# A transformer block in float32: the first group's scores without the stack, LN1 ahead in the prologue, and weight splitting moved to GpSimd

## The chip, the cores and the metric

The kernel runs on one NeuronCore of one Trainium2 chip. The metric is device microseconds of one execution; the median of 3 runs is 912.12 us (911.6 to 913.35). Engines: PE (TensorE), DVE (VectorE), ACT (ScalarE), POOL (GpSimd); SP issues most DMAs.

## The reference, cut to what matters

Input x is 32 x 256 tokens of width 256; adj is a boolean mask of 32 x 256 x 256; 8 heads of width 32; the inner width of the MLP is 1024; everything is float32.

```python
nx = layernorm(x, ln1_g, ln1_b)
q, k, v = nx @ Wq + bq, nx @ Wk + bk, nx @ Wv + bv      # 8 heads of 32
scores = where(adj, q @ k.T / sqrt(32), -1e9)
out = softmax(scores) @ v @ Wo + bo
x = x + out
nx = layernorm(x, ln2_g, ln2_b)
return x + gelu(nx @ W1 + b1) @ W2 + b2
```

## The kernel before, in words

The 32 batches are worked in 16 groups of two (512 tokens). `body(j)` is written once per engine and runs for j = 0 to 18: in body j, group j gets LN1 and its q and k projections, group j-1 its attention, group j-2 its output projection, LN2 and the first MLP product, group j-3 the second MLP product. Attention of a group is 16 steps (t); steps 0 to 7 are heads 0 to 3 of both batches (c = 0), steps 8 to 15 heads 4 to 7 (c = 1). Each engine runs its own list in a fixed order, and semaphores join the lists.

Matrix products keep float32's precision by splitting each operand into a high part (rounded to float32r) and the rest, and adding three products (`three`, L332). The gains of the layer norms are multiplied into the weights, and their offsets are turned into additions to the biases by products with one column (`beta_product`, L320). A weight is split in two: ACT rounds the high part (`round_weight`, L535 to L543), DVE subtracts for the low part of Wq, Wk and Wv (L668), POOL for W1, Wo and W2 (L881, L943, L888).

For scores, the high and low parts of q and of k lie in `proj` with a head in 32 rows. Four combinations of high and low are brought under one another, so that one product over 128 rows adds all four: this is `stack`, filled by DMAs inside the core. `stack_head` (L240) issues one DMA per head group g and combination r, 16 for one c. SP issues them in `fill_stack`; in body 0 ACT issues 8 of them. `scores(a, t)` (L349) then needs two products for a step, one for each 128 queries. They alternate between two PSUM banks. Behind them: `maxima` (DVE, L693), `exps` (ACT, L555), `invert` (DVE, L699), `scale_probs` (POOL, L903), `turn` (PE transposes, L364), copies (ACT L565, DVE L707), `values` (PE, L381).

On SP's queue a body has this order: x of the next group for LN1, store, load of `x_mid` (x for the residual, to which POOL adds bo, L908), first stack, store, load of the other `x_mid` half, second stack, mask of the next group.

In body 0 PE does Wq's and Wk's offsets, the transposes of LN1, projections QK0 and QK1 (c = 0: q and k), Wv's offset, QK2 and QK3 (c = 1), then the offsets with Wo and W1 (L506, L320), then the scores of steps 0 and 1.

Of the kernel before, what the change touches and what calls it, by code (L numbers as in the profile page):

```python
# [11 lines left out]
P = 128  # L12
# [17 lines left out]


STEPS = 16
# [4 lines left out]
HID_LO_BY_DVE = (1, 4, 7)  # L37

# [41 lines left out]
def gnn_block(nc, x, adj, columns, bo_row, b2_row, wq, wk, wv, wo, w1, w2, out):  # L80
# [20 lines left out]
    with ExitStack() as ctx:  # L101
# [61 lines left out]
        def chunks_in(place, count):  # L163
# [3 lines left out]
            "wq": chunks_in(probs[:, 2], KC), "wk": chunks_in(probs[:, 3], KC), "wv": chunks_in(probs[:, 1], KC),  # L167
            "wo": hidden[:, 2].rearrange("p (c n) -> p c n", c=KC), "w1": chunks_in(probs_t[:, 4:8], KC),
        }
        raw_w2 = [x_mid[:, 1], chunks_in(hidden[:, 0:2], FC // 2)]  # L170
        gained_w1 = chunks_in(probs_t[:, 0:4], KC)
# [65 lines left out]
        def stack_head(engine, c, g, r):  # L237

            parts = (slice(0, 3, 2), slice(0, 4, 3), slice(1, 3, 1), slice(1, 4, 2))[r]
            engine.dma_start(stack[HD * r:HD * r + HD, :, 4 * c + g].bitcast(F32),  # L240
                             proj[HD * g:HD * g + HD, c, parts].bitcast(F32)).then_inc(stacked[2 * c + g // 2], 16)

        def of_quad(quad):

            return quad % GB, quad // GB

# [9 lines left out]
        def _(sp):  # L256
            sp.dma_start(norm1[:], x_dram[:, 0:TILES]).then_inc(x_ln1_in, 16)
            load_weight(sp, "wk", wk)
            sp.dma_start(adj_u8[:], adj_dram[:, 0:TILES]).then_inc(adj_in, 16)
            sp.dma_start(bo_all[:], bo_row.partition_broadcast(P)).then_inc(rows_in, 16)  # L260
            sp.dma_start(b2_all[:], b2_row.partition_broadcast(P)).then_inc(rows_in, 16)
            for half in range(2):
                sp.dma_start(raw_w2[half], w2.rearrange("(c p) n -> p c n", p=P)[:, FC // 2 * half:FC // 2 * (half + 1)]
                             ).then_inc(w_in["w2"], 16)

# [5 lines left out]
            def load_x_mid(j, b):  # L271

                if j == 2:
                    sp.wait_ge(w_lo_ready["w2"], 2)
# [4 lines left out]
            def fill_stack(j, c):  # L279

                wait(sp, scores_ready, STEPS * (j - 1) + 8 * (c + 1))
                wait_read(sp, j, f"QK{2 * c}")
                wait_read(sp, j, f"QK{2 * c + 1}")
                for g in range(4):
                    if j == 0 and c == 0 and g >= 2:
                        continue
                    for r in range(4):
                        stack_head(sp, c, g, r)

            def body(j):  # L290
# [3 lines left out]
                if plan.has(j, 3):  # L294
                    store(j, 0)
                if plan.has(j, 1):
# [18 lines left out]
        def _(pe):  # L315
# [11 lines left out]
            pe.wait_ge(ident_ready, 2)  # L327
# [14 lines left out]
            def scores(a, t):  # L342
                b, c = of_quad(t // 4)
                h = 4 * c + t % 4
# [77 lines left out]
            def project(j, m):  # L422
# [4 lines left out]
                if j == 0 and m < 2:  # L427
                    pe.wait_ge(w_lo_ready["wk" if m % 2 else "wq"], KC)
                wait_free(pe, j, unit)
# [36 lines left out]
            def dense_first(j, t):  # L466
# [7 lines left out]
                if plan.has(j, 0) and t in (7, 8):  # L474
                    turn_norm1(j, t - 7)
                if plan.has(j, 0) and t in (10, 11):
                    project(j, t - 10)
# [8 lines left out]

            def body(j):
                now, attends, before = plan.has(j, 0), plan.has(j, 1), plan.has(j, 2)
                if j == 1:
                    pe.wait_ge(b1_ready, 1)  # L490
                for t in range(STEPS):
                    if attends and 2 <= t + 1 < STEPS:
                        scores(j - 1, t + 1)
                    if j == 0 and t == 11:
# [7 lines left out]
                if j == 0:  # L502
                    pe.wait_ge(w_in["wo"], 16)
                    pe.wait_ge(bv_spread, 1)
                    for k in range(KC):
                        last = pe.matmul(pt_bank[1][:, 0:H], bv_wide[:, k, :], raw["wo"][:, k, :],  # L506
                                         start=(k == 0), stop=(k == KC - 1))
                    last.then_inc(bo_mm, 1)
                    beta_product(dense[2], "w1", 0, BE2, b1_mm)
                for f in range(FC):  # L510
# [8 lines left out]
                    if now and f in (3, 5):  # L519
# [5 lines left out]
        def _(act):  # L525
            act.dma_start(cols[:], columns).then_inc(cols_in, 16)
            for name, w in (("wq", wq), ("wv", wv), ("wo", wo), ("w1", w1)):
                load_weight(act, name, w)

            def round_weight(name):  # L530

                if name == "w2":
                    act.wait_ge(w_in[name], 2 * 16)
                    for half in range(2):
                        nc.scalar.copy(split[name][0][:, FC // 2 * half:FC // 2 * (half + 1)], raw_w2[half]  # L535
                                       ).then_inc(w_hi_ready[name], 1)
                    return
                act.wait_ge(w_in[name], 16)
                if name not in gain:
                    nc.scalar.copy(split[name][0][:], raw[name]).then_inc(w_hi_ready[name], 1)  # L540
                    return
# [5 lines left out]
            act.wait_ge(cols_in, 16)  # L547
            round_weight("wq")
# [10 lines left out]
            def copy_turned(j, t):  # L559
# [4 lines left out]
                wait(act, pv_done, QUADS * a + t // 4 - 1)  # L564
                nc.scalar.copy(probs_t[:, t % 8, :], pt_bank[t % 2][:]).then_inc(pt_by_act, 1)  # L565
# [21 lines left out]
            def split_proj(j, m):  # L587
                unit = f"QK{m}"
                wait_filled(act, j, unit)
                if m % 2 == 0:  # L590
                    wait(act, stacked[m], 16 * STACK_DMAS * j)
                    wait(act, stacked[m + 1], 16 * STACK_DMAS * j)
# [20 lines left out]
            def body(j):  # L613
# [3 lines left out]
                for t in range(STEPS):  # L617
# [8 lines left out]
                    if now and t in (8, 9):  # L626
                        split_norm1(j, t - 8)
                    if now and t in (11, 12):
                        split_proj(j, t - 11)
                    if j == 0 and t == 12:  # L630
                        round_weight("wv")

                        wait_read(act, j, "QK0")
                        wait_read(act, j, "QK1")
                        for g in (2, 3):
                            for r in range(4):
                                stack_head(act, 0, g, r)
                    if now and t == 15:
# [5 lines left out]
                if now:  # L644
                    split_proj(j, 3)
                if j == 0:
                    round_weight("w1")
                    round_weight("wo")
                    round_weight("w2")
# [13 lines left out]
        def _(dve):  # L663
# [37 lines left out]
            def copy_turned(j, t):  # L701
# [4 lines left out]
                wait(dve, pv_done, QUADS * a + t // 4 - 1)  # L706
                nc.vector.tensor_copy(probs_t[:, t % 8, :], pt_bank[t % 2][:]).then_inc(pt_by_dve, 1)  # L707
# [41 lines left out]
            def ln2_normalise(j, b):  # L749
                if j == 2 and b == 0:  # L750
                    dve.wait_ge(w_lo_ready["w2"], 4)
# [28 lines left out]
            def body(j):  # L780
                now, attends, before, last = (plan.has(j, back) for back in (0, 1, 2, 3))
                for t in range(STEPS):
# [8 lines left out]
                    if now and t in (5, 6) and j > 0:  # L791
                        ln1_normalise(j, 2 * (t - 5))
                        ln1_normalise(j, 2 * (t - 5) + 1)
# [4 lines left out]
                    if now and t in (8, 9):  # L798
                        split_norm1(j, t - 8)
                    if last and t == 9:  # L800
                        add_mlp(j, 0)
                    if now and t in (11, 12):
                        split_proj(j, t - 11)
                    if j == 0 and t == 12:
                        dve.wait_ge(bv_mm, 1)
# [5 lines left out]
                        split_weight("wv")  # L811
# [5 lines left out]
                    if now and t == 15:  # L817
# [3 lines left out]
                if now:  # L821
# [4 lines left out]
                if j == 0:  # L826
                    dve.wait_ge(rows_in, 2 * 16)
                    dve.wait_ge(bo_mm, 1)
# [159 lines left out]
```

## Time and profile before

| | us |
|---|---|
| median of 3 runs | 912.12 |
| the profiled execution | 911.44 |
| its span, first to last instruction | 909.6 |
| PE busy | 853.7 (94%) |
| DVE busy | 667.6 (73%) |
| ACT busy | 588.7 (65%) |
| POOL busy | 516.7 (57%) |

The mean granted clock is 0.989. A line number with an engine names a source line; a label in square brackets gives how long the engine was idle before the instruction and what ended it. Successive matmuls are pipelined, so that their listed lengths overlap: the distance from one start to the next is what one costs in a row of equals.

### The profile page before, as it was taken

What the parts mean: (1) busy time and instruction counts of PE and PEld (TensorE: products, weight loads), DVE (VectorE), ACT (ScalarE), POOL (GpSimd) and SP (SyncE); (2) the same over time, 40 slices, a digit from 0 to 9 for tenths busy, and PEclk for the clock granted to TensorE, in tenths of its full rate; (3) what the DMA queues carried; (4) which work ended last, traced back from release to release, by engine and by line L of the source; (5) the groups of instructions that cost most, each with busy time, mean ns of one, the idle gap of its engine ahead of it and who ended that gap; (6) DMA issues with size and microseconds to landing.
All of it is one profiled execution on the core that took longest, in us unless ns stands there. A gap on an engine that the chain in (4) does not pass through costs nothing.

```text
span 909.6 us, 19371 instructions
## 1 busy us (share of the span) xinstructions
PE 853.7 (94%) x6332; PEld 731.8 (80%) x6332; DVE 667.6 (73%) x2203; ACT 588.7 (65%) x1577; POOL 516.7 (57%) x784
## 2 busy tenths in 40 slices
PE   5677699999999999999999999999999999999988
PEld 5656588888888888888888888888888888889877
DVE  3467878696887869687786968778696877868643
ACT  2466766686766667676666866666686766668611
POOL 2456566574656657465665746565574656557532
PEclk9689999999999999999999999999999999999999
DMA  6917381635427162543716354371725437072100
GB/s 202 192 35 171 79 193 48 149 68 139 122 75 184 51 157 67 134 120 82 180 48 162 74 131 111 90 173 48 172 66 125 114 93 170 25 168 53 36 24 24
DMA packets 78211, 99.07 MB, mean 109 GB/s; under 512 B 18208, under 2 KB 45088, under 8 KB 78112
## 3 DMA queue, kind: packets, MB, share of 16 engines
q1 hardware_dynamic: 76240, 94.93, 42.7%
q10 hardware_dynamic: 1872, 2.90, 1.2%
q8 instruction: 52, 0.85, 0.4%
q14 instruction: 47, 0.39, 0.1%
HBM read 22.29 MB, written 8.39 MB: 34 GB/s over the span
## 4 chain that ended last, share of the span: by engine, by line
PE 63%; DVE 21%; issue 5%; POOL 4%; ACT 3%; DMA 2%; SPq 2%; ACTq 0%; DVEq 0%
PE dense L332 28%; PE dense L398 15%; PE pt_bank L364 8%; DVE probs L693 6%; PE pv_bank L381 5%; PE score_bank L349 4%; DVE norm L762 3%; DVE stats L746 2%; DVE hid_lo L777 2%; DVE x_mid L743 2%; POOL probs L903 2%; PE dense L409 2%; SPq L240 2%; DVE hid_hi L774 2%; POOL rstd L868 1%
## 5 line engine op out<-in xcount | busy, mean ns | idle before, releaser
L903 POOL TENSOR_SCALAR probs<-probs,row_inv 128x256 f32<-128x256 f32 x512 | 247.4, 496 | 227.4 <-DVE row_inv L699 223.9
L555 ACT ACTIVATE probs<-probs,neg_max 128x256 f32<-128x256 f32 x512 | 256.2, 504 | 56.8 <-DVE neg_max L693 56.3
L693 DVE CUSTOM_DVE_ANT_0 probs<-score_bank,mask_add 128x256 f32<-128x256 f32 x512 | 194.6, 416 | 50.3 <-PE score_bank L349 49.9
L950 POOL TENSOR_TENSOR hid_lo<-hidden,hid_hi 128x512 fp32r<-128x512 f32 x80 | 107.3, 1348 | 108.1 <-DVE hid_hi L774 108.1
L364 PE MATMUL pt_bank<-ident,probs 128*128 128x128 f32 x1024 | 158.0, 277 | 7.8 <-POOL probs L903 7.6
L398 PE MATMUL dense<-w_hi,hid_hi 128*128 128x256 f32 x512 | 153.5, 300 | 3.6 <-DVE x_mid L743 2.8
L565 ACT COPY probs_t<-pt_bank 128x512 f32<-128x512 f32 x160 | 93.7, 586 | 81.5 <-PE pt_bank L364 81.3
L398 PE MATMUL dense<-w_hi,hid_lo 128*128 128x256 f32 x512 | 143.6, 280 | 0.0
L398 PE MATMUL dense<-w_lo,hid_hi 128*128 128x256 f32 x512 | 143.4, 280 | 0.0
L364 PEld LDWEIGHTS pt_bank<-ident,probs 128*128 128x128 f32 x1024 | 118.4, 141 | 29.3 <-POOL probs L903 11.2
L774 DVE CAST hid_hi<-hidden 128x512 fp32r<-128x512 f32 x128 | 85.1, 675 | 72.9 <-ACT hidden L610 72.4
L610 ACT ACTIVATE hidden<-dense,b_col 128x512 f32<-128x512 f32 x128 | 84.9, 689 | 78.5 <-PE dense L332 77.6
L349 PE MATMUL score_bank<-stack 128*128 128x256 f32 x512 | 112.6, 302 | 9.3 <-DMA stack<-proj 8.7
L332 PE MATMUL dense<-norm_hi,w_hi 128*128 128x512 f32 x256 | 105.1, 411 | 0.9 <-DVE x_mid L770 0.9
L349 PEld LDWEIGHTS score_bank<-stack 128*128 128x128 f32 x512 | 81.1, 192 | 27.3 <-issue 14.9
L332 PE MATMUL dense<-norm_lo,w_hi 128*128 128x512 f32 x256 | 101.6, 397 | 0.0
L332 PE MATMUL dense<-norm_hi,w_lo 128*128 128x512 f32 x256 | 100.9, 394 | 0.0
L398 PEld LDWEIGHTS dense<-w_hi,hid_hi 128*128 128x128 f32 x512 | 96.7, 189 | 4.2 <-DVE x_mid L743 3.0
L555 ACT ACTIVATION_READ_ACCUMULATOR probs<-probs,neg_max 128x1 f32 x512 | 97.1, 190 | 0.0
L398 PEld LDWEIGHTS dense<-w_lo,hid_hi 128*128 128x128 f32 x512 | 96.9, 189 | 0.0
L398 PEld LDWEIGHTS dense<-w_hi,hid_lo 128*128 128x128 f32 x512 | 96.5, 188 | 0.0
L381 PE MATMUL pv_bank<-probs_t,v_nat 128*32 128x256 f32 x1024 | 70.2, 392 | 8.9 <-DVE probs_t L707 6.9
(95 smaller groups left out, 1688.7 us busy)
## 6 DMA issues: line engine op xcount, KB each, us to landing
stack<-proj SPq DMA_DIRECT2D x504, 128.0 KB, 2.5
norm<-in_x SPq DMA_DIRECT2D x16, 512.0 KB, 4.1
x_mid<-in_x SPq DMA_DIRECT2D x32, 256.0 KB, 2.8
out<-x_mid SPq DMA_DIRECT2D x32, 256.0 KB, 2.5
adj_u<-in_adj SPq DMA_DIRECT2D x16, 128.0 KB, 2.6
probs_t<-in_w ACTq DMA_DIRECT2D x1, 1024.0 KB, 12.3
stack<-proj ACTq DMA_DIRECT2D x8, 128.0 KB, 4.7
x_mid<-in_w SPq DMA_DIRECT2D x1, 512.0 KB, 11.8
```

Source lines behind the costliest of these rows:

```text
L332: last = pe.matmul(bank, lhs(a, c), rhs(b, c), start=(c == 0 and n == 0), stop=(c == KC - 1 and n == 2))
L349: last = pe.matmul(score_bank[t % 2][:, S * q:S * q + S], stack[:, 0, h, S * b + P * q:S * b + P * q + P], stack[:, 1, h, S * b:S * b + S] ...
L364: last = pe.transpose(pt_bank[t % 2][:, S * k + P * q:S * k + P * q + P], probs[:, t % 4, q, P * k:P * k + P], ident[:])
L381: last = pe.matmul(pv_bank[HD * g:HD * g + HD, S * (quad % 2):S * (quad % 2) + S], v_nat[:, b, k, HD * h:HD * h + HD], probs_t[:, (4 * qua ...
L398: last = pe.matmul(bank_of(unit)[:, H * u:H * u + H], hid[a][:, piece, P * tile:P * tile + P], split["w2"][b][:, piece, :], start=(piece = ...
L555: nc.scalar.activation(probs[:, t % 4, q, :], probs[:, t % 4, q, :], ACT.Exp, bias=neg_max[:, t, q:q + 1], scale=-1.0, accum_out=row_sum[: ...
L565: nc.scalar.copy(probs_t[:, t % 8, :], pt_bank[t % 2][:]).then_inc(pt_by_act, 1)
L610: nc.scalar.activation(hidden[:, f % HIDDEN_RING, :], bank_of(unit)[:], ACT.Gelu, bias=b1_col[:, f:f + 1], scale=1.0).then_inc(read[plan.b ...
L693: nc.vector.tensor_tensor_reduce(probs[:, t % 4, q, :], score_bank[t % 2][:, S * q:S * q + S], mask_add[:, QT * b + q, :], -SCALE, HUGE, A ...
L774: nc.vector.tensor_copy(hid_hi[:, f, :], hidden[:, f % HIDDEN_RING, :]).then_inc(hid_hi_ready, 1)
L903: last = nc.gpsimd.tensor_scalar(probs[:, t % 4, q, :], probs[:, t % 4, q, :], row_inv[:, t, q:q + 1], 1.0, ALU.mult, ALU.mult)
L950: nc.gpsimd.tensor_tensor(hid_lo[:, f, :], hidden[:, f % HIDDEN_RING, :], hid_hi[:, f, :].bitcast(F32), ALU.subtract).then_inc(hid_lo_by_p ...
```

## The change

In the first group, heads 0 to 3 are scored by products over 32 rows taken from `proj` directly: four for each 128 queries, added up in PSUM, so 8 a step instead of 2. The 16 stack DMAs of that half are no longer issued, and the counts of `stacked` take that into account. The scores of steps 0 and 1 move ahead of QK2 and QK3, whose splitting (`split_proj`) moves into body 1. ACT's rounding of QK0 in body 1 waits until the eight direct steps are done, since it overwrites `proj`.

In the prologue DVE normalises before it splits Wq, and splits Wk behind LN1's low parts. ACT begins with a copy of the bv column. PE runs 14 products of the identity ahead of the offsets, 14 behind them, 7 behind LN1's transposes and 3 ahead of the first scores (`stay_warm`). The offsets with Wo and W1 move from body 0 into step 4 of body 1 (`fold_offsets`). In body 1 LN1 comes two steps earlier, and in body 2 the projections come one step later.

The high parts of W1, Wo and W2 are rounded by POOL instead of ACT: W1 in body 0; Wo and the first half of W2 in body 1, steps 5, 8 and 11; the second half of W2 in body 2, steps 0 and 3. Before, POOL subtracted for W2 in body 1, steps 2, 5, 8 and 11. The raw weights lie in other places: W1 in `x_mid`, Wv in `probs_t`, and the second half of W2 is loaded by SP in body 1. W1 is loaded by SP's queue instead of ACT's, ahead of the rows of bo and b2.

The diff, cut to its core:

```diff
+PARTS = ((0, 2), (0, 3), (1, 2), (1, 3))
...
+        def ln1_slot(j):
+            return 5 if j == 1 else 7
+        def qk_slot(j):
+            return 11 if j == 2 else 10
...
+            of_q, of_k = PARTS[r]
+            parts = slice(of_q, of_k + 1, of_k - of_q)
...
+        def stack_count(pair, groups):
+            return 16 * STACK_DMAS * (groups - (pair < 2))
...
-                wait(sp, scores_ready, STEPS * (j - 1) + 8 * (c + 1))
+                if (j, c) == (0, 0):
+                    return
+                if (j, c) != (1, 0):
+                    wait(sp, scores_ready, STEPS * (j - 1) + 8 * (c + 1))
...
+                if j == 1:
+                    sp.wait_ge(w1_gained, KC)
+                    sp.wait_ge(b1_mm, 1)
+                    load_w2(1)
...
+            def stay_warm(count):
+                for _ in range(count):
+                    pe.matmul(score_bank[1][:, 0:P], ident[:], ident[:], start=True, stop=True)
+            pe.wait_ge(ident_ready, 2)
+            stay_warm(WARMING)
...
+                wait(pe, max_ready, 2 * (STEPS * a + t - 1))
+                if (a, c) == (0, 0):
+                    if t == 0:
+                        wait_read(pe, 0, "QK0")
+                        wait_read(pe, 0, "QK1")
+                    for q in range(QT):
+                        for r, (of_q, of_k) in enumerate(PARTS):
+                            last = pe.matmul(score_bank[t % 2][:, S * q:S * q + S],
+                                             proj[HD * g:HD * g + HD, 0, of_q, S * b + P * q:S * b + P * q + P],
+                                             proj[HD * g:HD * g + HD, 0, of_k, S * b:S * b + S], start=(r == 0),
+                                             stop=(r == 3))
+                    last.then_inc(scores_ready, 1)
+                    return
                 if t in (0, 2, 8, 10):
-                    wait(pe, stacked[h // 2], 16 * STACK_DMAS * (a + 1))
-                wait(pe, max_ready, 2 * (STEPS * a + t - 1))
+                    wait(pe, stacked[h // 2], stack_count(h // 2, a + 1))
...
+            def fold_offsets():
+                pe.wait_ge(w_in["wo"], 16)
+                pe.wait_ge(bv_spread, 1)
+                for k in range(KC):
+                    last = pe.matmul(dense[1][:, 0:H], bv_wide[:, k, :], raw["wo"][:, k, :], start=(k == 0),
+                                     stop=(k == KC - 1))
+                last.then_inc(bo_mm, 1)
+                beta_product(dense[1], "w1", H, BE2, b1_mm)
...
+                    if j == 0 and t == 12:
                         beta_product(pt_bank[0], "wv", 0, BE1, bv_mm)
+                        stay_warm(WARMING // 4)
+                        scores(0, 0)
+                        scores(0, 1)
+                    if j == 1 and t == 2:
+                        pe.wait_ge(bv_ready, 1)
+                    if j == 1 and t == 4:
+                        wait_read(pe, 0, "QK2")
+                        fold_offsets()
...
+                    if j == 0 and t == 8:
+                        stay_warm(WARMING // 2)
...
+            nc.scalar.activation(bv_col[:], cols[:, BV:BV + KC], ACT.Identity, scale=1.0)
...
+                if (j, m) == (1, 0):
+                    act.wait_ge(scores_ready, 8)
...
+                    if j == 0 and t == 9:
+                        split_weight("wk")
...
+                        maxima(0, 0)
+                        maxima(0, 1)
+                        split_weight("wv")
...
+                    if j == 1 and t == 1:
                         dve.wait_ge(bv_mm, 1)
...
-            split_weight("wq")
             for t in range(TILES):
                 ln1_normalise(0, t)
-            split_weight("wk")
+            split_weight("wq")
...
+                    nc.gpsimd.tensor_copy(split["w1"][0][:, k, :], gained_w1[:, k, :]).then_inc(w_hi_ready["w1"], 1)
...
+            def split_wo():
+                hi, lo = split["wo"]
+                pool.wait_ge(w_in["wo"], 16)
+                nc.gpsimd.tensor_copy(hi[:], raw["wo"]).then_inc(w_hi_ready["wo"], 1)
+                pool.wait_ge(w_hi_ready["wo"], 1)
+                nc.gpsimd.tensor_tensor(lo[:], raw["wo"], hi[:].bitcast(F32), ALU.subtract).then_inc(w_lo_ready["wo"], 1)
...
+                place = raw_w2[quarter // 2][:, 2 * (quarter % 2):2 * (quarter % 2) + 2]
+                pool.wait_ge(w_in["w2"], 16 * (quarter // 2 + 1))
+                nc.gpsimd.tensor_copy(hi[:, chunks], place).then_inc(w_hi_ready["w2"], 1)
+                pool.wait_ge(w_hi_ready["w2"], quarter + 1)
+                nc.gpsimd.tensor_tensor(lo[:, chunks], place, hi[:, chunks].bitcast(F32),
+                                        ALU.subtract).then_inc(w_lo_ready["w2"], 1)
...
-                    if j == 1 and t in (2, 5, 8, 11):
-                        split_w2((t - 2) // 3)
+                    if j == 1 and t == 5:
+                        split_wo()
+                    if j == 1 and t in (8, 11):
+                        split_w2((t - 8) // 3)
+                    if j == 2 and t in (0, 3):
+                        split_w2(2 + t // 3)
```

## Rows read from the trace of the kernel before

**Rows 1.** The page's first line.
```profile
span 909.6 us, 19371 instructions
```

**Rows 2.** Windows: length, busy time of each engine (instructions), granted clock, DMA share, GB/s.
```profile
36.80:79.40 42.60, 33.21 (x220) 25.84 (x221) 26.54 (x111) 27.07 (x86) 25.45 (x43) 0.83 0.43 96
79.40:116.70 37.30, 28.47 (x222) 22.90 (x222) 28.96 (x117) 26.39 (x85) 21.22 (x41) 1.00 0.53 126
116.70:164.00 47.30, 46.31 (x351) 40.42 (x351) 37.92 (x124) 33.43 (x90) 28.52 (x43) 1.00 0.42 104
```

**Rows 3.** Timeline of PE, 0 to 40: start, length, what [idle before].
```profile
6.64 3.54 PE L320 MATMUL pv_bank<-cols,probs 128*128 128x1 f32 x16 [6.64 <-DMA probs<-in_wq]
11.34 1.94 PE L409 MATMUL dense<-ident,norm 128*128 128x128 f32 x8 [1.16 <-DVE norm L762]
...
15.29 0.63 PE L332 MATMUL dense<-norm_lo,wq_hi 128*128 128x512 f32 x1
15.72 0.63 PE L332 MATMUL dense<-norm_hi,wq_lo 128*128 128x512 f32 x1
...
21.27 0.63 PE L332 MATMUL dense<-norm_hi,wk_lo 128*128 128x512 f32 x1
...
24.84 0.40 PE L332 MATMUL dense<-norm_hi,wk_hi 128*128 128x512 f32 x1
25.07 0.40 PE L332 MATMUL dense<-norm_lo,wk_hi 128*128 128x512 f32 x1
...
25.55 1.03 PE L506 MATMUL pt_bank<-hidden,bv_wide 128*128 128x256 f32 x4
26.41 3.63 PE L320 MATMUL dense<-cols,probs_t 128*128 128x1 f32 x32
36.87 1.23 PE L349 MATMUL score_bank<-stack 128*128 128x256 f32 x4 [6.83 <-DMA stack<-proj]
```

**Rows 4.** Timeline of DVE, 0 to 62.
```profile
22.65 0.75 DVE L732 SCALAR_TENSOR_TENSOR proj<-dense,qk_bias,proj 128x512 fp32r<-128x512 f32 x1 [3.52 <-ACT proj L593]
```

**Rows 5.** Timeline of SP's queue, 0 to 112.
```profile
23.50 18.03 SPq L240 DMA_DIRECT2D stack<-proj  x24
...
70.15 10.53 SPq L240 DMA_DIRECT2D stack<-proj  x16
80.72 0.59 SPq L276 DMA_DIRECT2D x_mid<-in_x  x1
```

**Rows 6.** Timeline of PE, 50 to 84.
```profile
51.41 1.94 PE L381 MATMUL pv_bank<-probs_t,v_nat 128*32 128x256 f32 x16 [1.75 <-DVE probs_t L707]
...
60.18 0.48 PE L332 MATMUL dense<-norm_hi,wq_hi 128*128 128x512 f32 x1 [2.82 <-issue]
...
73.08 1.07 PE L381 MATMUL pv_bank<-probs_t,v_nat 128*32 128x256 f32 x16 [1.03 <-ACT probs_t L565]
```

**Rows 7.** Groups by form, weight loads: instructions | busy, mean ns | idle before.
```profile
L332 PEld LDWEIGHTS dense<-norm_lo,wq_hi 128*128 128x128 f32 x4 | 1.3, 331 | 0.3
...
L349 PEld LDWEIGHTS score_bank<-stack 128*128 128x128 f32 x60 | 9.4, 189 | 2.0 <-issue 1.6
```

**Rows 8.** Groups by form, POOL.
```profile
L938 POOL TENSOR_SCALAR mask_add<-adj_u 128x1024 f32<-128x1024 uint8 x16 | 16.8, 1049 | 1.4
...
L881 POOL TENSOR_TENSOR w_lo<-probs_t,w_hi 128x1024 fp32r<-128x1024 f32 x2 | 4.7, 2345 | 14.0 <-ACT w_hi L543 14.0
...
L888 POOL TENSOR_TENSOR w_lo<-hidden,w_hi 128x512 fp32r<-128x512 f32 x2 | 2.6, 1277 | 0.0
```

**Rows 9.** Timeline of POOL, 0 to 100.
```profile
1.20 0.29 POOL L859 TENSOR_SCALAR_AFFINE_SELECT ident<-ident 128x128 f32<-128x128 f32 x1 [0.24 <-POOL ident L857]
...
84.00 1.30 POOL L908 TENSOR_TENSOR x_mid<-x_mid,bo_all 128x512 f32<-128x512 f32 x1 [4.56 <-DMA x_mid<-in_x]
85.41 2.77 POOL L903 TENSOR_SCALAR probs<-probs,row_inv 128x256 f32<-128x256 f32 x6
...
93.09 1.05 POOL L903 TENSOR_SCALAR probs<-probs,row_inv 128x256 f32<-128x256 f32 x2 [0.51 <-DVE row_inv L699]
```

More of the change, by code:

```diff
@@ L37 @@
 HID_LO_BY_DVE = (1, 4, 7)
+WARMING = 14
 class Plan:
@@ L428, in project @@
                     pe.wait_ge(w_lo_ready["wk" if m % 2 else "wq"], KC)
+                if j == 1 and m == 0:
+                    pe.wait_ge(b1_ready, 1)
                 wait_free(pe, j, unit)
@@ L473, in dense_first @@
                     turn_norm2(j, t - 5)
[L474 to L477, printed above, removed]
+                if plan.has(j, 0) and t - ln1_slot(j) in (0, 1):
+                    turn_norm1(j, t - ln1_slot(j))
+                if plan.has(j, 0) and t - qk_slot(j) in (0, 1):
+                    project(j, t - qk_slot(j))
             def dense_second(j, t, pieces):
@@ L501, in body @@
                         values(j, (t - 6) // 4)
[L502 to L509, printed above, removed]
                 for f in range(FC):
@@ L518, in body @@
                         values(j, 3)
-                    if now and f in (3, 5):
+                    if now and j > 0 and f in (3, 5):
                         scores(j, (f - 3) // 2)
@@ L526, in _ @@
             act.dma_start(cols[:], columns).then_inc(cols_in, 16)
-            for name, w in (("wq", wq), ("wv", wv), ("wo", wo), ("w1", w1)):
+            for name, w in (("wq", wq), ("wv", wv), ("wo", wo)):
                 load_weight(act, name, w)
             def round_weight(name):
[L532 to L537, printed above, removed]
                 act.wait_ge(w_in[name], 16)
-                if name not in gain:
-                    nc.scalar.copy(split[name][0][:], raw[name]).then_inc(w_hi_ready[name], 1)
-                    return
                 for k in range(KC):
@@ L625, in body @@
                         split_attn(j, (t - 7) // 4)
[L626 to L629, printed above, removed]
+                    if now and t - ln1_slot(j) in (1, 2):
+                        split_norm1(j, t - ln1_slot(j) - 1)
+                    if now and t - qk_slot(j) in (1, 2):
+                        split_proj(j, t - qk_slot(j) - 1)
                     if j == 0 and t == 12:
                         round_weight("wv")
[L633 to L638, printed above, removed]
+                    if j == 1 and t in (0, 1):
+                        split_proj(0, 2 + t)
+                    if now and j > 0 and t == 15:
                         split_proj(j, 2)
@@ L643, in body @@
                     act.wait_ge(b1_ready, 1)
-                if now:
+                if now and j > 0:
                     split_proj(j, 3)
[L646 to L649, printed above, removed]
                 if attends:
@@ L816, in body @@
                         add_mlp(j, 1)
-                    if now and t == 15:
+                    if j == 1 and t in (0, 1):
+                        split_proj(0, 2 + t)
+                    if now and j > 0 and t == 15:
                         split_proj(j, 2)
@@ L820, in body @@
                         copy_turned(j, t - 2)
-                if now:
+                    if j == 1 and t == 6:
+                        add_offsets()
+                if now and j > 0:
                     split_proj(j, 3)
```

93 lines of the change are left out of this document (48 added, 45 removed).

## The prediction

> **What bounds the kernel now.** I began with the windows by stage [rows 2]. From about 117 us on TensorE is busy 46.3 of 47.3 us at a granted clock of 1.00, and the code of those stages (groups from the third on) is the same in both kernels. So everything behind that point counts as a block of fixed length, and the change is worth what it moves the moment at which TensorE fills up. Ahead of that point there is slack: in the window from 36.8 to 79.4, which is the first group's attention, TensorE is busy 33.2 of 42.6 us with a granted clock of 0.83, and in the next one 28.5 of 37.3 us [rows 2].
>
> Next I read PE's own timeline from the start [rows 3]. The reader is to see three waits: for the first weights (6.64 us), for the normalised tokens before the transposes at 11.34, and 6.83 us in front of the first scores at 36.87, which the row puts on the transfer `stack<-proj`. The last operands of that transfer came early: the second projection's last low part is written on VectorE at 22.65 + 0.75 = 23.40 [rows 4], and at 23.50 SP begins to issue [rows 5]. So 36.87 - 23.40 = 13.5 us pass between "q and k are known" and "the first scores start", and PE fills part of this with the other projections and the offset products (25.55 to 30.04).
>
> Then SP's queue [rows 5]: one stack takes 16 issues, 10.53 us where nothing else is in the way, and the load of `x_mid` stands behind it at 80.72. POOL waits 4.56 us for that load, to 84.00, and then works without a pause through scalings and deviations to about 92.6, with its next gap before 93.09 [rows 9]. So the second stage hangs on: key projection read, 16 issues, a load, POOL. A head start in the first stage is carried through this chain unless something new on POOL eats it.
>
> **The change, part by part.** The sum is made against the profiled execution: span 909.6 us [rows 1], 911.44 us in all, so 1.8 us lie around it; the median of 912.12 is 0.7 us above that execution.
>
> *1. Up to the first scores.* TensorE's level here is seen from the spacing of equal products: 512 columns stand 0.43 us apart at 15.29 and 15.72, and 0.23 us apart at 24.84 and 25.07 [rows 3]: the levels of 1.2 and 2.4 GHz. A warming product is plain fp32: the two 256-column ones at 25.55 take 26.41 - 25.55 = 0.86 us at the high level [rows 3], so one of 128 columns 0.215 us, and 0.43 at the low one. The first 14 cost 6.0 us and can start when the identity is made, 1.20 + 0.29 = 1.5 us [rows 9]: they end at 7.5, 0.9 us after the weights had let the offset products start at 6.64. Those take 3.54 us at the low level, 1.8 at the high one; the second 14 take 3.0 or 6.0. So the transposes come at 12.3 (all high from 7.5) to 17.0 (all low); I take 13.0, near the first, because the high spacing at 24.84 also came behind products that had stood close together [rows 3]. That is 1.7 us later than 11.34. Doing LN1 before Wq's low half on VectorE ends up under these products: it gains nothing alone.
>
> From transposes to projections there are 14.86 - 11.34 = 3.5 us now (15.29 less one spacing); 8 transposes at the high level give back about 1 us, so the projections start at 15.5. Twelve products at 0.23 end at 18.3. From the last product's stream (21.27 + 0.43) to the low part at 23.40 it takes 1.7 us [rows 3, 4]; Wv's offset and three or four warming products (0.9 + 0.65 us) fit into it. First scores: 20.0 instead of 36.87, **-16.8 us**. Leaving out 16 of the stack issues, and ACT's eight, has its value in this number alone.
>
> *2. The first attention stage.* Added to PE between the first scores and the x_mid load: direct scores are 64 products for 8 steps where there were 16, 48 x 0.115 us (half of 0.23 for 256 columns) = 5.5; the other two projections, formerly hidden in the wait for the stack, 12 x 0.23 = 2.8; the folded offsets 0.86 + 3.63 = 4.5 [rows 3]. In all 12.8 us. Given back: the granted clock of 0.83 means about a third of the stage at the low level, 14 us of it, some 11 of them busy: up to 5.6 us if PE stays at the high level (the eight value products show both: 1.94 and 1.07 us [rows 6]); and 9.4 us of PE idle time [rows 2], such as the 2.82 before 60.18 [rows 6], which the added products fill in the stage's first half but not in its last. I take 5 and 5 of these. So the stage grows by 2.8 us: **+2.8**.
>
> A 32-row product is nowhere in this trace. Nearest rows: the value products, on 32-column tiles, at 1.07 / 16 = 0.067 us each [rows 6] (low end: 64 x -0.048 = -3.1 us), and a weight load that isn't hidden, 0.189 + 0.115 = 0.30 us (64 x 0.19 = +11.8 us; at the low level 0.331 + 0.215 = 0.55, +27.8 us) [rows 7]. I take 0.115, because full-height weight loads of 0.189 us mean already vanish behind products 0.115 apart. The Trainium skill ("TensorE: Matmul & The Clock Gate", Part 3, The mechanism) speaks against this: there a weight load runs beside a product in flight only where the two use different row groups, and all eight products of a direct step use one. The rows disagree for full height, where every load has the same row groups and is hidden; for 32 rows no run shows it. By that sentence the time would be that of the third rival below.
>
> *3. The weights on POOL.* W1's copies stand in the prologue: two gains and two copies at the 1.05 of the one-input row, low halves 4.7 [rows 8], 8.9 us after W1 lands, then a deviation of about one more. The first scaling stands behind them on POOL. PE wants it for the first transposes, which come after the first scores (20.0), two more projections (2.8), four direct steps (3.7) and a values' projection (1.4), at about 28 less one scaling of 1 us. So W1 may land as late as 17 without cost, and each us beyond that costs one; all that the rows say is that its offset products run without a wait at 26.41 [rows 3], which bounds this at 0 to 9. I take nothing, since W1 stands fourth on its queue and half a megabyte less is asked for beside it. Wo and the first half of W2 replace subtractions in the same stage: nothing. The second half of W2 now stands in the second stage, between scalings, in the stretch in which POOL has no pause (85.41 on): two copies of 0.5 and two subtractions of 1.28, 3.6 us [rows 8] (a copy of 512 costs 0.5 by the one-input row, 1.28 at most: 3.6 to 5.1). Gaps such as the 0.51 before 93.09 [rows 9] and the projection that is moved one slot back in that stage take up the rest: **+2.0**, with 0 and 5.1 as ends.
>
> *4. Waits that are added.* The wait for the offset of bv before the values' projection holds PE's whole queue, but VectorE needs only its place in line for it: under 1 us, inside item 2's waits. SP's second W2 load waits on things done before the transposes release the load ahead of it: nothing. SP's first stack now starts after the fourth projection, at about 27.5; 16 issues at 0.66 to 0.75 us [rows 5] end at 38 to 39.5, a landing takes up to 36.87 - (23.50 + 8 x 0.75) = 7.4 us, so the tenth step's operands are there at 40.5 to 46.9, wanted at about 44.7: 0 to 2.2 us, taken as nothing.
>
> Sum: -16.8 + 2.8 + 2.0 = -12.0; 911.44 - 12.0 = 899.4, and with the 0.7 to the median **900.0 us**.
>
> **Rivals.**
> *The clock is not given back.* The offset products (32 of one column, 3.63 us [rows 3]) now stand in the middle of the first stage. If the stage stays near 0.83, the 5 us of item 2 go: 905; with the late stack (2.2) 907, and transposes at 17.0 instead of 13.0, or W1's landing late, would take 4 more. For it: in the old stage the low level is there at 51.41, long after the high one was reached [rows 6]. Against: the added work closes just those gaps.
> *More than that is gained.* 32-row products overlap (-3.1) and POOL's pieces vanish in gaps (-2.0), and more idle time is filled: 890 to 894.
> *Direct products with their loads in the open, high level.* 0.30 us each: 900.0 + 11.8 = 911.8, no change.
> *The same at the low level* (the slower side). Place: the eight direct steps in PE's queue; price 0.55 us for each of 64 products, 900.0 + 27.8 = 928. It decides from 0.115 + 12.0 / 64 = 0.30 us per product on: above that the steps cost more than the stack's wait did.
>
> **How the numbers follow.** The forecast's own range is 893 to 904, chance 0.58; smaller gain (904 to 910, the first rival) 0.20; larger (under 893, the second) 0.08; no change (the third) 0.06; slower (the fourth) 0.08. About 0.2% (1.8 us) is what a measurement here can tell from no change. Faster: 0.58 + 0.20 + 0.08 = 0.86; same 0.06; slower 0.08. The range goes to 890 below and 909 above, which leaves out about 0.15.
>
> **What would show it.** First scores at 19 to 21 us; 256-column direct products 0.115 apart (0.3 apart would be the third rival, 0.5 the fourth); 512-column projections at 0.23 from the first one on; the x_mid load behind the second stack at 65 to 68 instead of 80.72; POOL's row-sum scalings of the second stage with two breaks of 1.8 us; and from then on the same rows as before, some 12 us earlier. A first stage longer than 47 us, or transposes after 15 us, would make the number wrong.

## The result and the profile after

The changed kernel takes 907.28 us (median of 5; 905.1 to 909.21), the one before 912.21 beside it: ratio 0.9938, interval 0.9921 to 0.9955. So 4.9 us (0.6%) came where 12.1 were forecast. The profiled execution took 907.7 us; from its page:

```profile
span 905.9 us, 19604 instructions
...
PEclk9889899999999999999999999999999999999999
```

The digits of granted clock (slices of 22.6 us) show an 8 in three slices between 23 and 113 us. The stages as windows (same columns as [rows 2]; first scores to output projection, from there to W1's first product, and the next stretch):

```profile
21.60:72.30 50.70, 46.80 (x316) 37.99 (x317) 30.60 (x127) 28.67 (x88) 25.38 (x44) 0.87 0.42 102
72.30:111.90 39.60, 31.26 (x222) 24.78 (x222) 30.23 (x117) 26.43 (x85) 24.74 (x45) 0.91 0.46 113
111.90:159.00 47.10, 46.10 (x349) 40.24 (x349) 37.74 (x124) 33.26 (x88) 28.44 (x42) 1.00 0.44 108
```

The last one is nearly as in [rows 2] (46.1 of 47.1 us busy, 46.3 of 47.3 before); so the time lies ahead of 112 us. Yet the first stage, which was 42.6 us long, is now 50.7 us long, with TensorE busy 46.8 us of it, and the granted clock has only risen from 0.83 to 0.87. TensorE's timeline (answers to [rows 3, 6]) shows where:

```profile
12.26 1.04 PE L468 MATMUL dense<-ident,norm 128*128 128x128 f32 x8
...
18.32 0.50 PE L377 MATMUL dense<-norm_hi,wk_hi 128*128 128x512 f32 x1 [1.71 <-DVE wk_lo L726]
...
21.63 1.76 PE L399 MATMUL score_bank<-proj 32*128 32x256 f32 x16
...
33.78 1.21 PE L399 MATMUL score_bank<-proj 32*128 32x256 f32 x8
...
35.88 5.17 PE L358 MATMUL dense<-cols,x_mid 128*128 128x1 f32 x32
...
41.94 2.07 PE L399 MATMUL score_bank<-proj 32*128 32x256 f32 x8
...
45.84 2.07 PE L399 MATMUL score_bank<-proj 32*128 32x256 f32 x8
...
54.72 0.40 PE L377 MATMUL dense<-norm_hi,wq_hi 128*128 128x512 f32 x1
```

Its window from 40 to 60 us:

```profile
40.00:60.00 20.00, 19.39 (x117) 15.20 (x118) 10.92 (x45) 11.14 (x36) 10.13 (x18) 0.72 0.35 97
```

The first scores start at 21.63 instead of 36.87, and the direct products cost what the forecast had for them: 16 in about 1.7 us, 0.106 each. The projection of Wk waits 1.71 us for `wk_lo`. Then the 32 one-column products of W1's offsets (L358) take 5.17 us, and the direct steps behind them 2.0 us each to the start of what follows (41.94 to 43.94) instead of 1.14 (33.78 to 34.92). That is the low level: the granted clock from 40 to 60 us is 0.72, though TensorE is busy for 19.4 of these 20 us. It lasts until about 51 us. Group 1's projections, at 60.18 before [rows 6], come at 54.72. SP's queue carries that on, against [rows 5]:

```profile
29.70 11.31 SPq L256 DMA_DIRECT2D stack<-proj  x16
...
63.04 10.37 SPq L256 DMA_DIRECT2D stack<-proj  x16
73.45 0.59 SPq L309 DMA_DIRECT2D x_mid<-in_x  x1
```

The load of `x_mid` is issued at 73.45 instead of 80.72. Of a head start of 15.2 us 7.3 are left. On POOL, behind this load (against [rows 9]):

```profile
76.80 1.30 POOL L990 TENSOR_TENSOR x_mid<-x_mid,bo_all 128x512 f32<-128x512 f32 x1 [4.44 <-DMA x_mid<-in_x]
...
79.09 0.61 POOL L968 CAST w_hi<-x_mid 128x512 fp32r<-128x512 f32 x1
79.79 1.29 POOL L970 TENSOR_TENSOR w_lo<-x_mid,w_hi 128x512 fp32r<-128x512 f32 x1
...
86.08 0.61 POOL L968 CAST w_hi<-x_mid 128x512 fp32r<-128x512 f32 x1
86.77 1.26 POOL L970 TENSOR_TENSOR w_lo<-x_mid,w_hi 128x512 fp32r<-128x512 f32 x1
...
91.20 1.05 POOL L985 TENSOR_SCALAR probs<-probs,row_inv 128x256 f32<-128x256 f32 x2 [1.11 <-DVE row_inv L757]
```

Here the second half of W2 stands, 0.6 + 1.3 us twice, in the stretch that has no pause. W1's first product starts at 111.96 instead of 116.76: 4.8 us are left, and the span is 3.7 us shorter. The 1.1 us between the two went behind that point and stay unexplained.

### The profile page after: what moved, and what is told of

It reads as the page before. It is cut to its first block, busy times and chain, and to the rows that moved or that the text cites. A ratio compares the mean times of both kernels' runs of the same rounds, so it can differ in the third digit from the quotient of the medians.

```text
span 905.9 us, 19604 instructions
## 1 busy us (share of the span) xinstructions
PE 869.2 (96%) x6456; PEld 746.6 (82%) x6456; DVE 671.3 (74%) x2203; ACT 584.9 (65%) x1573; POOL 522.0 (58%) x791
## 4 chain that ended last, share of the span: by engine, by line
PE 67%; DVE 21%; issue 5%; POOL 4%; ACT 2%; SPq 1%; DMA 0%; DVEq 0%; POOLq 0%; ACTq 0%
PE dense L377 28%; PE dense L457 15%; PE pt_bank L423 9%; DVE probs L751 6%; PE pv_bank L440 6%; PE score_bank L408 4%; DVE norm L821 2%; DVE stats L805 2%; DVE hid_lo L836 2%; POOL probs L985 2%; DVE x_mid L802 2%; PE dense L468 2%; DVE hid_hi L833 2%; ACT hidden L676 1%; POOL rstd L936 1%
## 5 line engine op out<-in xcount | busy, mean ns | idle before, releaser
L408 PE MATMUL score_bank<-stack 128*128 128x256 f32 x496 | 108.0, 299 | 1.6 <-DMA stack<-proj 1.6
L408 PEld LDWEIGHTS score_bank<-stack 128*128 128x128 f32 x496 | 77.8, 190 | 18.8 <-issue 15.2
```

What stands on the lines that cost most here:

```text
L408: last = pe.matmul(score_bank[t % 2][:, S * q:S * q + S], stack[:, 0, h, S * b + P * q:S * b + P * q + P], stack[:, 1, h, S * b:S * b + S] ...
```

## The experiments

My theory from this trace: the head start is there, and three things take it back. The largest is the one-column products, by the time that they occupy and by the low level behind them; the others are `wk_lo` and W2's pieces. The rivals: the stage is paced by its chain or by the stack (then removing the products gains little); occupancy alone; and a low level that comes from elsewhere. The last three columns are milestones: the start of the first scores, of the `x_mid` load behind the second stack, and of W1's first product, in us, from the profiled execution of each kernel, which can lie a few us off its median. e1 and e6 leave W1's offset out and so compute something else; they are there to tell causes apart.

| kernel | median | ratio to before [interval] | first scores | x_mid load | W1's first |
|---|---|---|---|---|---|
| before | 912.21 | | 36.87 | 80.72 | 116.76 |
| after | 907.28 | 0.9938 [0.9921, 0.9955] | 21.63 | 73.45 | 111.96 |
| after_again | 907.26 | 0.9948 [0.9926, 0.9971] | 23.07 | 77.08 | 115.11 |
| e1_no_w1_offsets | 896.62 | 0.9831 [0.9803, 0.9859] | 19.31 | 62.24 | 100.77 |
| e6_dense_in_place | 900.74 | 0.9868 [0.9852, 0.9883] | 19.55 | 65.40 | 103.47 |
| e7_dense_offsets | 900.19 | 0.9876 [0.9859, 0.9893] | 22.90 | 68.55 | 105.62 |
| e3_wk_first | 904.83 | 0.9912 [0.9897, 0.9927] | 19.51 | 69.64 | 107.98 |
| e4_w2_late | 902.67 | 0.9879 [0.9856, 0.9902] | 21.82 | 74.34 | 109.09 |
| e2_offsets_early | 901.43 | 0.9889 [0.9865, 0.9913] | 22.55 | 68.77 | 106.87 |
| e5_three | 898.93 | 0.9849 [0.9829, 0.9869] | 20.57 | 65.23 | 99.31 |
| e8_no_warming | 906.68 | 0.9934 [0.9920, 0.9949] | 20.14 | 74.79 | 112.83 |
| e11_place_dense | 894.50 | 0.9813 [0.9800, 0.9827] | 19.75 | 65.32 | 99.33 |
| e9_early_dense | 893.34 | 0.9803 [0.9789, 0.9817] | 20.46 | 64.46 | 100.43 |
| e10_early_dense_cold | 895.26 | 0.9821 [0.9805, 0.9838] | 21.39 | 66.09 | 99.93 |

**Leaving the offset products out (e1).**

```diff
-                beta_product(dense[1], "w1", H, BE2, b1_mm)
+                pe.matmul(dense[1][:, H:H + FC], ident[:], cols[:, 0:FC], start=True, stop=True).then_inc(b1_mm, 1)
```

> Leaves out W1's offset products (32 one-column instructions, 5.2 us at 35.9 in the trace after; one small product writes their place). Theory: the stage is lost because these products stand in TensorE's queue and because the low level comes behind them (spacing of 32-row products 0.24 instead of 0.11 until about 51 us). Then 5.2 us go directly and about 5 of the 10.7 us of PE work between 40.9 and 51.5 go with the level: projections of group 1 at 45 to 46 instead of 54.7, the x_mid load behind the second stack at 64 to 66 instead of 73.5, time 897 to 900. Rival 1 (the stage is paced by the chain scores, maxima, exponentials, scaling or by the stack): the wait moves to another engine, at most 2 us gained, 905 or more. Rival 2 (occupancy alone, the level doesn't matter or stays low anyway): 5 us, 902.

Measured: 896.62, 10.7 us under after and just under the theory's range. Timeline of TensorE, and the window from 40 to 60:

```profile
34.27 1.21 PE L399 MATMUL score_bank<-proj 32*128 32x256 f32 x8
...
36.44 1.21 PE L399 MATMUL score_bank<-proj 32*128 32x256 f32 x8
...
42.82 0.39 PE L377 MATMUL dense<-norm_hi,wq_hi 128*128 128x512 f32 x1
```

```profile
40.00:60.00 20.00, 16.51 (x129) 12.31 (x131) 15.67 (x66) 15.56 (x47) 15.33 (x27) 1.00 0.58 147
```

The direct steps at 34 to 37 us stay at 1.21 with the tail (the high level), the granted clock is 1.00 where it was 0.72, and group 1's projections start at 42.82. So TensorE's queue was what held the stage, and its chain lets it be some 9 us shorter: 42.9 us from the first scores to the x_mid load (19.31 to 62.24) instead of 51.8. Another 2 us of the milestones are `wk_lo`, which happened not to be held up here (below).

**Equal length, dense columns (e6).** W1's offset is left out as in e1, and 17 products of the identity follow each other ahead of Wo's offset.

```diff
+                for _ in range(17):
+                    pe.matmul(dense[1][:, 0:P], ident[:], ident[:], start=True, stop=True)
...
```

> Leaves out W1's offset too, but puts 17 warming products (128 columns of plain fp32, 3.7 us at the high level) in their place. Tells the products' length from the level behind them. Theory: the level stays high, so about 1.5 us (5.2 less 3.7) and the 5 us of the level come back: group 1's projections at 48 to 49, time 900 to 902. If only the occupied time counts: 905 to 907, as after. If the level falls here as well (granted clock of 40 to 60 still near 0.72), the one-column products aren't its cause.

```profile
38.29 1.21 PE L399 MATMUL score_bank<-proj 32*128 32x256 f32 x8
...
40.45 1.21 PE L399 MATMUL score_bank<-proj 32*128 32x256 f32 x8
```

```profile
40.00:60.00 20.00, 17.10 (x141) 13.05 (x140) 16.22 (x70) 16.43 (x53) 15.03 (x27) 1.00 0.42 113
```

900.74: the level stays high behind products that occupy TensorE for about as long (34 instructions, 4.1 us busy). So of e1's 10.7 us about 4.1 are occupancy (896.62 to 900.74) and at most 6.5 the level (900.74 to 907.28): in the profiled execution of e6 `wk_lo` was not held up either, and a part of the 6.5 can be that.

**The offsets themselves with dense columns (e7).** Each instruction streams 128 equal columns; the outputs overlap, and the next chunk writes over what isn't wanted.

```diff
-last = pe.matmul(bank[:, column + m:column + m + 1], raw[name][:, k, P * m:P * m + P],
-                 cols[:, beta + k:beta + k + 1], ...)
+last = pe.matmul(bank[:, column + m:column + m + width], raw[name][:, k, P * m:P * m + P],
+                 cols[:, beta + k:beta + k + 1].broadcast_to([P, width]), ...)
...
-beta_product(dense[1], "w1", H, BE2, b1_mm)
+beta_product(dense[1], "w1", H, BE2, b1_mm, width=P)
```

> All work kept, W1's offsets where the change put them, but each of the 32 instructions streams 128 equal columns instead of one; its outputs overlap the next chunk's place and are written over by it, so that the same eight columns remain. Theory (the one-column products bring the low level): the 32 instructions take 3.6 to 4.0 us as before, the 32-row products behind them stay 0.11 apart, granted clock of 40 to 60 at 1.00, time 900 to 902 (the stand-in products gave 900.7). Rival (the level falls for the length of the wait around them or for the small work behind them): 905 to 908.

```profile
37.16 3.73 PE L358 MATMUL dense<-cols,x_mid 128*128 128x128 f32 x32
...
41.26 1.20 PE L400 MATMUL score_bank<-proj 32*128 32x256 f32 x8
...
43.42 1.20 PE L400 MATMUL score_bank<-proj 32*128 32x256 f32 x8
```

```profile
40.00:60.00 20.00, 18.07 (x143) 14.34 (x141) 14.82 (x62) 15.71 (x51) 13.36 (x24) 1.00 0.46 121
```

900.19: 128 times the columns in 3.73 us for the 32, against 3.63 with one column in [rows 3], and the direct steps behind them at 1.20. This is the plainest test of the level: instruction count, place and weights are those of after, and `wk_lo` was held up in its profiled execution as it was there. Its interval lies wholly under that of after; the medians are 7.1 us apart, the ratios, each to its own runs of before, 5.7 us. From the first scores to the x_mid load it takes 45.7 us.

In the profiled executions the granted clock from 40 to 60 us was 1.00 in all of the eight kernels that have no one-column products of W1 in this stage (the three above, e2, e5, e9, e10 and e11), and 0.66 to 0.82 in the five that have them (after, after_again, e3, e4, e8).

**GpSimd waits for Wk (e3).**

```diff
                 pool.wait_ge(w_hi_ready["w1"], k + 1)
+                pool.wait_ge(w_lo_ready["wk"], KC)
```

> GpSimd waits with W1's low halves until VectorE has written Wk's low half (0.99 and 2.58 us for two instructions that take 0.475 elsewhere, while GpSimd's two-input subtraction runs). Theory: the two slow each other, so Wk's low half ends at 15.8 instead of 18.2, the second projection follows the first without its 1.71 us wait, first scores at 20.0 instead of 21.6, and the stage, being full on PE, carries it to the end: 905.5 (-1.7). Rival: the second Wk instruction is slow for another reason, no change, 907. Rival: the 1.7 us are lost again in front of the values' projection (bv, 0.42 now): 906.5 to 907.

904.83, 2.4 us under after, though the two intervals touch. What the edit does is seen in the summary of line L726 (VectorE; shortest, median and longest of two instructions in ns, then the starts of the two), for after, with GpSimd's subtraction beside it, for e3, and for e1, which hasn't the edit:

```profile
L726 DVE SCALAR_TENSOR_TENSOR wk_lo<-probs,cols,wk_hi x2: 985/1781/2577, 14.8 to 15.7; 128x256 fp32r<-128x256 f32 x2
...
15.46 5.05 POOL L953 TENSOR_TENSOR w_lo<-probs_t,w_hi 128x1024 fp32r<-128x1024 f32 x2
```

```profile
L726 DVE SCALAR_TENSOR_TENSOR wk_lo<-probs,cols,wk_hi x2: 472/876/1279, 14.5 to 15.7; 128x256 fp32r<-128x256 f32 x2
```

```profile
L726 DVE SCALAR_TENSOR_TENSOR wk_lo<-probs,cols,wk_hi x2: 476/870/1264, 14.3 to 14.7; 128x256 fp32r<-128x256 f32 x2
```

Among the eight kernels without the edit the longest is 2.57 to 2.58 us in five and 1.25 to 1.26 in three (e1, e6, e8); in the five with it never over 1.37. In the five the second instruction starts at 15.6 to 15.9, just behind the start of GpSimd's subtraction; in the three it starts at 14.7 to 14.9, ahead of it. So without the edit it is a matter of which engine comes first by less than a microsecond, and the edit decides it. What remains in e3 is 1.28 us for an instruction of 0.47: it starts at 14.47 and ends 0.3 us behind GpSimd's copy of W1's high part, which runs to 15.48.

**W2's second half later (e4).**

```diff
-                    if j == 2 and t in (0, 3):
-                        split_w2(2 + t // 3)
+                    if j == 2 and t in (9, 11):
+                        split_w2(2 + (t - 9) // 2)
```

> The second half of W2 is split in steps 9 and 11 of body 2 instead of 0 and 3, behind the stretch in which GpSimd has no pause. Theory: the two pieces of 1.9 us delay the second LN2 deviation and the transposes there, and the low level seen from 88 to 95 follows from the gaps they open: W1's first product 2 to 4 us earlier than 112.0, time 903 to 905. Rival: the stage is bound by the x_mid load and the stack alone, no change, 907.

In after, and then in e4:

```profile
88.24 0.44 PE L477 MATMUL dense<-ident,hidden 128*128 128x128 f32 x2 [0.85 <-DVE hidden L816]
```

```profile
85.45 0.76 PE L477 MATMUL dense<-ident,hidden 128*128 128x128 f32 x4 [0.28 <-DVE hidden L816]
...
109.09 0.40 PE L377 MATMUL dense<-norm_hi,w_hi 128*128 128x512 f32 x1
```

902.67, 4.6 under after. From the x_mid load to W1's first product 34.8 us pass instead of 38.5 in after and 36.0 before. LN2's second transposes, in two pieces up to 88.7 in after, are one piece at 85.45. So the two pieces cost more in this place than the 2.0 us that I had given them, about 3.7. Low clock isn't the main part of that: in e7 and e11, which differ in this edit and e3's and were granted 1.00 throughout this stage, the same two stretches are 37.1 and 34.0 us.

**The yardstick.**

> The changed kernel unaltered, beside the others on the same chip: 905 to 909 as measured. Both theories expect that; its place in this study is the yardstick for the other three, and its trace shows whether Wk's second low half is held by GpSimd in every execution (first scores at 21.6) or only in some (19.3).

907.26, with a wider spread (900.85 to 913.08 in 12 runs). Its profiled execution has Wk's low half held (2.57 us), and the low level already ahead of Wv's offset:

```profile
19.53 0.63 PE L377 MATMUL dense<-norm_hi,wk_lo 128*128 128x512 f32 x1
19.96 1.70 PE L358 MATMUL pt_bank<-cols,probs_t 128*128 128x1 f32 x8
...
23.07 3.10 PE L399 MATMUL score_bank<-proj 32*128 32x256 f32 x16
```

Over the 12 runs the mean granted clock goes with the time, from 0.980 in the slowest to 0.994 in the fastest. So the changed kernel's time varies with how much of it falls to the low level, and one-column products are not all that brings that level: here it starts at about 19.4 us, behind a wait of 2.09 us for `wk_lo`, and in e7 a stretch of it (18.2 to about 21.5 us) begins directly behind the same wait.

**Offsets early (e2), and with the other two edits (e5).** Half of W1's offsets go where 7 warming products stood, half ahead of the first scores; W2 and Wk as in e4 and e3 for e5.

```diff
-                        stay_warm(WARMING // 4)
+                        beta_product(pt_bank[1], "w1", 0, BE2, b1_mm, range(FC // 2, FC))
...
-                        stay_warm(WARMING // 2)
+                        beta_product(pt_bank[1], "w1", 0, BE2, b1_mm, range(FC // 2))
...
-                beta_product(dense[1], "w1", H, BE2, b1_mm)
```

> All work kept. W1's offset products leave the attention stage: half of them stand where 7 warming products stood behind LN1's transposes, half in front of the first scores in place of 3 warming products, into a free bank. Theory (the loss is the one-column products and the level behind them): the stage gets what leaving them out gave, about 10 us, less about 1 us for the second half and up to 3 if the level falls in front of the projections: 897 to 901. Rival (the level falls with one-column products wherever they stand, and then the first stage starts low): 902 or more, with projections 0.43 apart at 15 to 18 us or direct products 0.24 apart at 20.

> All work kept: early offsets, GpSimd waiting for Wk's low half, W2's second half in steps 9 and 11. If the three losses add (10 less 1 to 3, 2, 4): 891 to 895. If they share a wait (what one gains the other no longer can): 895 to 898.

901.43 is just above what the theory had, 898.93 above even its rival. TensorE in e2:

```profile
20.70 1.93 PE L358 MATMUL pt_bank<-cols,x_mid 128*128 128x1 f32 x16
...
25.27 0.63 PE L377 MATMUL dense<-norm_hi,wq_hi 128*128 128x512 f32 x1
25.70 0.63 PE L377 MATMUL dense<-norm_lo,wq_hi 128*128 128x512 f32 x1
```

Behind the second half of the one-column products the 512-column projections are 0.43 apart again (25.27 to 25.70): the low level had moved with them. A second low stretch stands at 31.7 to 35 us, behind a wait of 0.87 us. So e2's rival was half right, and in e5 this low level eats into what the other two edits give (its projections at 23 to 25 us are 0.43 apart too).

**Dense columns with these edits (e11 in the change's place, e9 early), and e9 without warming (e10).**

> The same, and GpSimd waiting for Wk's low half and W2's second half in steps 9 and 11. If the three causes add: 901 less 1 to 2 less 3 to 4.6: 894 to 897. If GpSimd's W2 pieces only cost behind a low level: 898 to 900.

> The three edits of the earlier kernel with early offsets, and the offsets as 128 equal columns. There the low level came at 22 to 30 us, behind the one-column products in front of the first scores. Theory: with dense columns the first direct products and projections stay at 0.11 and 0.23, 4 us gained on its 898.9: 893 to 896. Rival (Wv's eight one-column instructions and the wait in front of the first scores suffice for the low level): 898 to 900.

> As the kernel with early dense offsets, without any warming products. Leaving out the warming alone changed nothing (906.7 to 907.3), since what the high level gave the first projections the wait behind the warming products took. Theory: here too within 2 us of the one with warming. Rival: now that nothing later brings the low level, the warming pays: 3 us or more slower without it.

```profile
18.50 2.03 PE L358 MATMUL pt_bank<-cols,x_mid 128*128 128x128 f32 x16
20.46 1.79 PE L400 MATMUL score_bank<-proj 32*128 32x256 f32 x16
```

894.50, 893.34 and 895.26. e11 lies where its theory had it if the three causes add, and e9 in its theory's range too. In e9 the first direct products and the projections behind them follow dense offsets and stay at 0.11 and 0.23 (in e5 those projections were at the low level); its median is 5.6 us under e5's (4.2 by the ratios), and it is the fastest version: 18.6 us under before. Where the dense offsets stand matters little (1.2 us, intervals overlapping).

**No warming in after (e8).** `WARMING = 0`.

> No warming products. Theory: the transposes no longer stand behind them (10.5 instead of 12.3), but the first twelve projection products cost 0.43 instead of 0.23 (2.4 us), and the level is reached later: first scores at 21 to 23, time 907 to 910, so the warming pays for little more than itself. Rival: the warming is what makes the first stage fast: 912 or more.

```profile
10.56 1.97 PE L468 MATMUL dense<-ident,norm 128*128 128x128 f32 x8 [0.88 <-DVE norm L821]
...
14.54 0.63 PE L377 MATMUL dense<-norm_lo,wq_hi 128*128 128x512 f32 x1
...
20.14 2.64 PE L399 MATMUL score_bank<-proj 32*128 32x256 f32 x16 [0.87 <-DVE proj L791]
```

906.68, as after. Without warming the transposes start at 10.56 instead of 12.26, and the first projections stand at the low level. The first scores come even earlier, but Wk's low half was not held up here, which is worth about 2 us. Part of the first direct products is at the low level (2.64 us for 16, 1.76 in after). In e10 it costs 1.9 us against e9 with overlapping intervals. That the warming pays can't be shown here.

## Why the prediction was right or wrong

*What bounds it* held: everything behind W1's first product is a block of nearly fixed length (span less that milestone is 792.8 to 794.9 us in all fourteen kernels), and the milestones ahead of it explain all but 1.1 us. In the two profiled executions the parts are -15.2 up to the first scores, +8.0 to the x_mid load, +2.5 to W1's first product and +1.1 behind it, -3.7 before rounding, where -16.8 + 2.8 + 2.0 was forecast.

*Item 1, the first scores*: -15.2 instead of -16.8. The transposes came at 12.26 (13.0 in the forecast), projections at 14.97 (15.5). The 1.7 us that PE then waits come from a collision that I hadn't looked for: GpSimd's part of W1 runs beside VectorE's Wk, which the change had moved there. I had asked what POOL's new work delays on POOL, not what it does to VectorE.

*Item 2 is the step that failed*: "up to 5.6 us if PE stays at the high level (...) I take 5". From the first scores to the x_mid load the stage takes 51.8 us (21.63 to 73.45) instead of 43.9; I had +2.8, it was +8.0. The reason given for it, that the added work closes the gaps, did come true and did not help: TensorE was busy 19.4 of 20 us there at a granted clock of 0.72. The 12.8 us of added products were right in kind, and the 32-row products right in price. With dense offsets in the same place (e7) the clock stays at 1.00 and the stage grows by 1.8 us (45.7 instead of 43.9), about the 2.8 forecast; e6 and e7 show that the level behind the offset products is worth 6 to 7 us. I had a rival at 0.20 that named these products' place and a clock that isn't given back, and gave it too little: the price of their place was taken from the trace (3.63 us), the price of what follows them was not asked in the sum. In the old trace they stood ahead of a wait of 6.83 us and could cost nothing more. That the result is that rival's 907 is in part luck: the stack was not late (PE doesn't wait for it in this stage), and the low level cost more than the 5 us that I had.

*Item 3*: +2.5 where +2.0 was forecast, but e4 shows the moved pieces as 3.7, so the near hit is luck: something else in that stage gave 1.3 back. The later projection slot may be it; no run shows that. W1's landing cost nothing, as assumed: GpSimd starts on it at 11.29 us.

*Item 4* held: PE waits 0.42 us for bv ahead of the values' projection.

*The third and fourth rivals* fell: 32-row products with one row group are 0.106 apart at the high level, and eight take 2.0 us at the low one, with their weight loads hidden. The Trainium skill's sentence ("TensorE: Matmul & The Clock Gate", Part 3, The mechanism) that loads run beside products only for different row groups does not hold here as it stands; the same section also lets a load run ahead into a background weight buffer, and no run here tells whether that is what happens. Its table under "Why this matters for your kernels" says that a single product over 32 rows takes the time of one over 128; the 0.106 beside 0.115 agrees nearly.

## What to carry to other kernels

Work that is cheap inside a wait isn't cheap elsewhere: before moving it, ask what runs behind it and at which clock. Where one-column products must stand amid dense ones, stream more columns through the same weights: e7 did it for 0.1 us of its own and gained 6 to 7. And when work moves to GpSimd, list what VectorE does in the same stretch.

## What the runs showed of the hardware

- TensorE was busy 19.4 of 20 us from 40 to 60 in after, and the granted clock was 0.72; with 128 columns in each offset instruction it was 1.00. Products at the low level followed within a few us on W1's one-column products at 35.9 in after, 20.7 in e2 and 18.7 in e5; they did not follow on those at 13.5 in e2 (1.84 us). The low level also came without such products just ahead: in after_again it stood before Wv's eight, in e7 it came behind the wait of 2.09 us, and from 90 to 95 us in after the granted clock was 0.50. What brings it in those places no run here shows.
- A plain fp32 instruction of 128 columns took about as long as one of one column: 3.73 us for 32 in e7 and 3.63 in the kernel before, both at the high level (5.17 in after, where the level fell).
- A VectorE instruction with two inputs from SBUF, 0.47 us alone, took 2.57 us beside a GpSimd subtraction of 2.5 us. The Trainium skill ("GPSIMD Engine Reference", 1. Specifications) says that the two share SBUF interfaces and contend when VectorE's instruction has two SBUF inputs; the trace agrees, and shows that about the whole length of GpSimd's instruction can be waited out.
